# A decoder layer on one core: TensorE steps in their neighbours' tile shapes, a transposed load of x, and a new order of the joint

## What was changed

- x of self-attention comes to the core already transposed: a second input `xT` (the same values, laid out on the host as features by tokens) is loaded in place of x, and the eight TensorE transposes of a self step go. The split into high and low parts reads SBUF in place of PSUM. The residual still reads x.
- Five kinds of TensorE steps get other shapes. The bias products get 128 rows with zeros below the three. The last tile of the down product gets 128 rows, the lower 64 of them zeros on both sides. The row maxima are transposed once, 128 by 128, where it was four times, 128 by 32, and are moved in 64 rows of 128 in place of 16 rows of 512. In cross-attention the product over the last 26 keys is four products 32 columns wide, where it was one product 128 columns wide. Six zero products are added once, as filling.
- The orders of the loop and of the joint are new on all engines, and with them the order of the two shared PSUM banks. `tail_exps` waits for one more signal.

```diff
-        bias3 = sb("bias3", [3, 2, HID], BF16)
-        ones3 = sb("ones3", [3, P], BF16)
+        bias3 = sb("bias3", [P, 2, HID], BF16)
+        ones3 = sb("ones3", [P, P], BF16)
...
-        for uses in ((("k", s + 2, 1), ("q", s + 2, 1), ("out", s - 1, 2)),
-                     (("v", s + 2, 1), ("v", s + 2, 0), ("y", s - 2, 1)),
-                     (("x", s + 3, 0),),
-                     (("out", s - 1, 3), ("heads", s - 1, 0), ("heads", s - 1, 1)),
-                     (("out", s, 0), ("y", s - 1, 0)),
-                     (("max", s + 1, 0), ("x", s + 3, 1)),
-                     (("out", s, 1), ("q", s + 3, 0)),
-                     (("k", s + 3, 0),)):
...
+        for uses in ((("k", s + 2, 0), ("k", s + 2, 1), ("q", s + 2, 1)),
+                     (("out", s - 1, 2), ("v", s + 2, 1), ("v", s + 2, 0)),
+                     (("y", s - 2, 1), ("x", s + 3, 0), ("out", s - 1, 3)),
+                     (("heads", s - 1, 0),),
+                     (("heads", s - 1, 1), ("out", s, 0), ("y", s - 1, 0)),
+                     (("max", s + 1, 0), ("x", s + 3, 1), ("out", s, 1)),
+                     (("q", s + 3, 0),),
+                     ()):
+            order += [u for u in uses if 0 <= u[1] < NS and (u[0] not in "kv" or u[1] % NCHUNK == 0)
+                      and (u[0] != "x" or is_cross(u[1]))]
...
+        xT_in = xtok.rearrange("p t n -> p (t n)").rearrange("p (k n) -> p k n", k=KT)
...
-                if s >= 1:
+                if s >= 1 and is_cross(s - 1):
                     sp.wait_ge(*filled(("x", s - 1, 0)))
                     sp.wait_ge(*filled(("x", s - 1, 1)))
+                elif s >= 1:
+                    sp.wait_ge(A.x_lo.sem, A.x_lo.at(2 * s))
+                if not is_cross(s):
+                    sp.dma_start(xT_in[:, :, :], t["xT"][s].rearrange("(k p) n -> p k n", p=P)).then_inc(A.x_in.sem, 16)
+                    return
...
-                    sp.dma_start(q_rows[s % 3][at:at + 2, :, :], nm_rows[s % 2][2 * PAIRS * j:2 * PAIRS * (j + 1), :]
+                    sp.dma_start(q_rows[s % 3][at:at + 2, :, :], nm_rows[s % 2][TILE * j:TILE * (j + 1), :]
...
+            def x_ready(s):
+                if is_cross(s):
+                    pe.wait_ge(*emptied(("x", s, 0)))
+                    pe.wait_ge(*emptied(("x", s, 1)))
+                else:
+                    pe.wait_ge(A.x_lo.sem, A.x_lo.at(2 * s + 2))
...
-                for tt in range(TILES):
-                    last = nc.tensor.transpose(bank_of(use).bitcast(BF16)[0:4 * PAIRS, tt * P:(tt + 1) * P],
-                                               nm_tok[s % 2][:, tt, :, :, :].rearrange("p j h g -> p (j h g)"),
-                                               identb[:, :])
-                last.then_inc(fill_of(use), 1)
+                nc.tensor.transpose(bank_of(use).bitcast(BF16)[:, 0:P],
+                                    nm_tok[s % 2][:, :, :, :, :].rearrange("p j h g t -> p (j h g t)"),
+                                    identb[:, :]).then_inc(fill_of(use), 1)
...
-                    nc.tensor.matmul(ps_o[:, :], vx_blk[par][:, grp, :], pr[1][:, 2, :],
-                                     start=False, stop=True, skip_group_check=True).then_inc(A.o_ps.sem, 1)
+                    for h in range(4):
+                        head = slice(32 * h, 32 * h + 32)
+                        last = nc.tensor.matmul(ps_o[head, :], vx_blk[par][:, grp, head], pr[1][:, 2, :],
+                                                start=False, stop=True, skip_group_check=True)
+                    last.then_inc(A.o_ps.sem, 1)
...
+                            if r < P:
+                                last = nc.tensor.matmul(bank[r:P, at:at + P], zeros[:, :], identb[:, :],
+                                                        start=True, stop=True)
...
-                tiles = [(a, P if a < FFT - 1 else FFR) for a in range(FFT)]
-                split_matmul(ps_y[:, 0:HID], [(hT_hi[0:r, a, :], hT_lo[0:r, a, :]) for a, r in tiles],
-                             [(wdT[0][0:r, a, :], wdT[1][0:r, a, :]) for a, r in tiles],
+                split_matmul(ps_y[:, 0:HID], [(hT_hi[:, a, :], hT_lo[:, a, :]) for a in range(FFT)],
+                             [(wdT[0][:, a, :], wdT[1][:, a, :]) for a in range(FFT)],
...
+                    nc.tensor.matmul(ps_h[FFR:P, (FFT - 1) * P:FFT * P], zeros[:, :], identb[:, :], start=True, stop=True)
...
+                act.wait_ge(A.o_ps.sem, A.o_ps.at(max(0, s * GROUPS + g // 2 - 1)))
...
-                nc.scalar.copy(xT_hi[:, k, :], bank_of(use)).then_inc(A.x_hi.sem, 1)
+                nc.scalar.copy(xT_hi[:, k, :], bank_of(use) if is_cross(s) else xT_in[:, k, :]).then_inc(A.x_hi.sem, 1)
...
+                else:
+                    nc.vector.tensor_tensor(xT_lo[:, k, :], xT_in[:, k, :], xT_hi[:, k, :], ALU.subtract
+                                            ).then_inc(A.x_lo.sem, 1)
...
+                high, low = [nm_tok[s % 2][:, :, i, :, :].rearrange("p j g t -> p t j g") for i in range(2)]
+                nc.gpsimd.tensor_copy(high, maxima).then_inc(A.nm_split.sem, 1)
...
             weigh(NS - 2, 2)
+            scores(NS - 1, 0)
             project_out(NS - 3, 2)
-            scores(NS - 1, 0)
-            cross_tail(NS - 1, 1)
-            transpose_heads(NS - 2, 0)
             transpose_weight(NS - 1, 3)
             project_out(NS - 3, 3)
+            transpose_out(NS - 2, 2)
             scores(NS - 1, 1)
             weigh(NS - 2, 3)
             scores(NS - 1, 2)
+            cross_tail(NS - 1, 1)
+            transpose_out(NS - 2, 3)
+            transpose_heads(NS - 2, 0)
...
```

More of the change, by code:

```diff
@@ L118, in middle_uses @@
     for s in range(-3, NS - 1):
-        for uses in ((("k", s + 2, 1), ("q", s + 2, 1), ("out", s - 1, 2)),
-                     (("v", s + 2, 1), ("v", s + 2, 0), ("y", s - 2, 1)),
-                     (("x", s + 3, 0),),
-                     (("out", s - 1, 3), ("heads", s - 1, 0), ("heads", s - 1, 1)),
-                     (("out", s, 0), ("y", s - 1, 0)),
-                     (("max", s + 1, 0), ("x", s + 3, 1)),
-                     (("out", s, 1), ("q", s + 3, 0)),
-                     (("k", s + 3, 0),)):
[L127 to L130, removed]
+        for uses in ((("k", s + 2, 0), ("k", s + 2, 1), ("q", s + 2, 1)),
[8 more added lines that the diff above has]
+                      and (u[0] != "x" or is_cross(u[1]))]
+    order += [("y", NS - 3, 1), ("out", NS - 2, 2), ("out", NS - 2, 3), ("heads", NS - 2, 0), ("heads", NS - 2, 1),
+              ("out", NS - 1, 0), ("out", NS - 1, 1), ("y", NS - 2, 1), ("y", NS - 2, 0), ("out", NS - 1, 2),
+              ("heads", NS - 1, 0), ("out", NS - 1, 3), ("heads", NS - 1, 1), ("y", NS - 1, 0), ("y", NS - 1, 1)]
     return {use: (n % 2, n // 2) for n, use in enumerate(order)}
@@ L265, in build_program @@
         nmax = [sb(f"nmax{c}", [P, TILES, 2, PAIRS]) for c in range(NCHUNK)]
-        nm_tok = [sb(f"nm_tok{i}", [P, TILES, 2, 2, PAIRS], BF16) for i in range(2)]
-        nm_rows = [sb(f"nm_rows{i}", [4 * PAIRS, CHUNK], BF16) for i in range(2)]
+        nm_tok = [sb(f"nm_tok{i}", [P, 2, 2, PAIRS, TILES], BF16) for i in range(2)]
+        nm_rows = [sb(f"nm_rows{i}", [4 * PAIRS * TILES, P], BF16) for i in range(2)]
         oT_raw = [sb(f"oT_raw{i}", [P, CHUNK]) for i in range(2)]
@@ L377, in __init__ @@
                 self.row_max = sig("vector", "row_max", 1)
+                self.x_lo = sig("vector", "x_lo", 2)
                 self.o_rsum = sig("vector", "o_rsum", 1)
@@ L717, in _ @@
                 load_x(s + 4)
-                move_v(s + 2)
+                store_quant(s - 3)
                 store(s - 2)
-                store_quant(s - 3)
+            load_res(tile(1))
             load_residual(NS - 2)
+            load_fx(tile(0))
+            store_quant(NS - 4)
             load_fx(tile(1))
-            load_fx(tile(0))
+            load_fx(tile(2))
+            load_fx(tile(4))
             store(NS - 3)
-            store_quant(NS - 4)
             load_fx(tile(3))
+            load_fx(tile(5))
             load_residual(NS - 1)
-            load_res(tile(1))
-            load_fx(tile(2))
             store_quant(NS - 3)
[L731 to L734, removed]
+            load_res(tile(0))
             load_fx(tile(7))
+            load_res(tile(2))
+            store_quant(NS - 2)
             load_fx(tile(6))
-            load_res(tile(0))
-            store_quant(NS - 2)
             store_out(tile(1))
             store_out(tile(0))
+            store(NS - 1)
+            store(NS - 2)
             load_res(tile(3))
             store_quant(NS - 1)
-            load_res(tile(2))
             def all_stored():
@@ L1123, in _ @@
                         cross_tail(s, g)
+                        project_k(s + 2, 0)
                         weigh(s - 1, 2)
                         rows(1)
+                        scores(s, g)
                         first_tail(s, g)
```

(225 more changed lines are left out.)

305 lines of the change are left out of this document (104 added, 201 removed).

## The program it belongs to

```python
def fp4_linear(x, w):                       # blocks of 16 along the last axis
    return jnp.einsum('bsk,nk->bsn', fp4_quant_dequant(x), fp4_quant_dequant(w))

x = _layernorm(x + self_attention(x))       # 16 heads of 16; windows of 256 queries
x = _layernorm(x + cross_attention(x, ctx)) # 16 heads of 16; 154 keys, biases on q, k, v and output
gate, y = fp4_linear(x, w_gate), fp4_linear(x, w_up)       # 256 -> 704
x = _layernorm(x + fp4_linear(_silu(gate) * y, w_down))    # 704 -> 256
```

## Where the time went without the edit

| what | value |
|---|---|
| time, median of 3 runs | 781.11 us (778.87 to 789.72) |
| the profiled execution | 786.79 us, its span 785.1 us |
| TensorE (PE) busy | 688.6 us, 88% of the span |
| VectorE (DVE) busy | 593.9 us, 76% |
| ScalarE (ACT) busy | 502.7 us, 64% |
| GpSimd (POOL) busy | 415.6 us, 53% |
| chain that ended last, by engine | PE 52%, DVE 13%, DMA 12%, issue 9%, ACT 6% |

### One profiled run, no edit

How to read it: one execution, slowest core, us unless ns; L and a number is a source line. 1 busy time by engine, 2 the same in 40 slices (tenths; PEclk the granted TensorE clock), 3 DMA queues, 4 the chain that set the end, 5 groups by cost and what they waited for, 6 DMA issues and landing times.

```text
span 785.1 us, 17014 instructions
## 1 busy us (share of the span) xinstructions
PE 688.6 (88%) x5958; PEld 407.6 (52%) x5958; DVE 593.9 (76%) x1248; ACT 502.7 (64%) x767; POOL 415.6 (53%) x426
## 2 busy tenths in 40 slices
PE   5368999888988989999989989988759999999984
PEld 3124566555555544445444434445436777777763
DVE  3266688878888789888888978468737888888882
ACT  2115677756876775765776776977545777777762
POOL 4602334335444353161052373467977888888883
PEclk9669899999999899999999989999788999999997
DMA  3637366367457447527527431322111111112111
GB/s 112 127 68 172 81 126 127 100 116 154 117 109 143 115 74 141 139 58 134 141 55 162 124 57 54 121 77 95 47 61 56 60 54 60 60 60 60 60 41 34
DMA packets 83661, 73.63 MB, mean 94 GB/s; under 512 B 13321, under 2 KB 82953, under 8 KB 83468
## 3 DMA queue, kind: packets, MB, share of 16 engines
q1 hardware_dynamic: 82732, 72.37, 38.8%
q10 hardware_dynamic: 864, 0.39, 0.2%
HBM read 45.26 MB, written 26.85 MB: 92 GB/s over the span
## 4 chain that ended last, share of the span: by engine, by line
PE 52%; DVE 13%; DMA 12%; issue 9%; ACT 6%; SPq 4%; POOL 3%; POOLq 0%; DVEq 0%; ACTq 0%
PE psum L762 10%; PE psum L763 9%; PE psum L764 9%; DMA area_b<-q_d 7%; DVE nmax L1770 4%; PE psum L1096 3%; PE psum L862 3%; SPq L620 3%; DMA q_d<-q_lo 2%; PE psum L957 2%; PE psum L955 2%; PE psum L980 2%; PE psum L902 1%; ACT area_f L1445 1%; PE psum L897 1%
## 5 line engine op out<-in xcount | busy, mean ns | idle before, releaser
L1770 DVE TENSOR_REDUCE nmax<-psum 128x2 f32<-128x308 f32 (+4 forms) x368 | 206.4, 603 | 67.8 <-PE psum L870 42.6
L1399 ACT ACTIVATE area_f<-psum 128x1024 f32<-128x1024 f32 x128 | 131.7, 1029 | 60.6 <-PE psum L897 31.6
L2161 POOL TENSOR_SCALAR_AFFINE_SELECT area_f<-area_f 128x1024 f32<-128x1024 f32 x64 | 75.5, 1181 | 115.0 <-ACT area_f L1399 114.5
L762 PE MATMUL psum<-w_f,fT_hi 128*128 128x352 bf16 x256 | 80.9, 316 | 5.6 <-DVE area_f L1868 5.5
L763 PE MATMUL psum<-w_f,fT_hi 128*128 128x352 bf16 x256 | 80.8, 315 | 0.0
L764 PE MATMUL psum<-w_f,fT_lo 128*128 128x352 bf16 x256 | 80.8, 315 | 0.0
L2171 POOL CAST nm_tok<-nmax 128x64 bf16<-128x64 f32 x16 | 3.8, 237 | 139.5 <-DVE nmax L1770 86.7
L762 PE MATMUL psum<-w_hi,hT_hi 128*128 128x256 bf16 x192 | 56.1, 292 | 18.0 <-DVE area_f L1887 16.8
L862 PE MATMUL psum<-k_rows,area_b 48*128 48x256 bf16 (+3 forms) x512 | 43.3, 244 | 26.9 <-DMA area_b<-q_d 20.2
L1417 ACT COPY oT_raw<-psum 128x512 f32<-128x512 f32 x64 | 37.5, 586 | 38.6 <-PE psum L957 25.0
L1408 ACT ACTIVATE area_f<-psum 128x512 f32<-128x512 f32 x96 | 57.4, 598 | 6.1 <-PE psum L922 4.8
(11 more groups left out here) (204 smaller groups left out, 1866.1 us busy)
## 6 DMA issues: line engine op xcount, KB each, us to landing
area_b<-q_d SPq DMA_DIRECT2D x96, 128.0 KB, 5.1
area_f<-x_d SPq DMA_DIRECT2D x16, 512.0 KB, 3.9
area_f<-in_x SPq DMA_DIRECT2D x8, 512.0 KB, 3.8
q_d<-q_hi SPq DMA_DIRECT2D x16, 256.0 KB, 3.0
q_d<-q_lo SPq DMA_DIRECT2D x16, 256.0 KB, 3.3
area_f<-in_x SPq DMA_DIRECT2D x16, 256.0 KB, 4.1
x_d<-area_f SPq DMA_DIRECT2D x16, 256.0 KB, 3.7
x_d<-area_f SPq DMA_DIRECT2D x8, 512.0 KB, 3.0
```

The costliest lines, as they stand in the source:

```text
L762: nc.tensor.matmul(out, wh, xh, start=start and i == 0, stop=False)
L1399: nc.scalar.activation(probs[g % 4][:, 0:2, :], ps_t[:, 0:2, :], ACT.Exp).then_inc(A.probs.sem, 1)
L1770: nc.vector.tensor_reduce(nmax[s % 2][:, tt, j, g0:g0 + np_], ps[:, j, 0:np_ * wide].rearrange("p (g n) -> p g n", n=wide), X, ALU.max, ne ...
L2161: nc.gpsimd.affine_select(diagonal, diagonal, [[0, 4], [SPAN, 2], [0, 2], [1, SPAN]], ALU.is_ge, 0.0, base=0, channel_multiplier=-1).then_ ...
```

## A guess before measuring

The prediction took TensorE to bound most of the kernel. Its savings summed to about 26 us, of which two thirds, 17 us, were counted as reaching the end, for 763 us, with a range of 747 to 779.

## On the chip

Faster: a run takes 1.1% less time than it did.

| what | before | after |
|---|---|---|
| time, median of 20 runs each, same chip | 785.03 us (778.87 to 792.2) | 779.06 us (768.85 to 787.15) |
| ratio after to before, 95% interval | | 0.989 (0.9858 to 0.9922) |
| the profiled execution, its span | 786.79 us, 785.1 us | 781.83 us, 780.1 us |
| median granted clock of TensorE over these runs after | | 0.929 (0.921 to 0.941) |

The change makes the kernel 1.1% faster by this ratio, about 8.6 us, where 2.3% had been forecast; the medians differ by 6.0 us, 0.8%.

What follows compares the result with a forecast made beforehand.

Steps and rivals of the forecast that it cites:

- The new order of the joint: Where the last attention step meets the FFN, TensorE idles 12 of 80 us; new order may bring or take a few us.
- The sum on TensorE: All savings of TensorE's steps together: about 26 us, two thirds of it, 17 us, counted as reaching the end.
- The transposes of x: Half of 128 f32 transposes go, at about 0.11 us from start to start; with edges some 8 us.
- The down product: In the FFN, going in and out of the 64-row shape costs about 0.18 us a tile, 32 tiles: 6 us.
- The four narrow products for the last 26 keys: In cross-attention they take about as long as one wide (1.00 us against 1.06), an edge saved: 2 us.
- the bias products: 32 products with shape edges of 0.20 us in and 0.21 us out: about 5 us.
- the transposes of the row maxima: Three of four a step go, with the edges about 0.35 us a step: 5 to 6 us.
- The other side: Attention loop held by VectorE, ScalarE and DMA chains; savings idle, TensorE behind late results: about 790 us.

## Review

### Why the prediction was right in direction and wrong in size

The kernel got 1.1% faster; forecast were 763 us, 2.3% less than the 781.11 us of before. The main cause of the gap is one line in the DMA queue's list: `move_v`, four DMAs of 6.5 KB that hold the queue for 3.6 us before each batch of cross-attention, now stands in front of the DMAs that bring the rows of q and k for the next scores. TensorE's waits at the first scores of those four steps grew from 3.2 us in all to 18.2. With that line alone back in its old place the change takes 0.9648 of the time before (0.956 to 0.9736) in place of 0.989, and the four waits add up to 6.5 us; with that line alone moved in the kernel before, that becomes 1.1% slower (0.7 to 1.5%).

- **"The new order of the joint may bring a few us or take them."** This is the step that failed. The prediction took the new orders as a matter of the joint alone (the stretch where the last attention step ends while the FFN starts), and put them at nothing in its forecast. But the diff reorders the loop, too, and the DMA queue's list in it, and there a single swap sits on the way q -> DRAM -> rows of q -> scores, which ends last at the start of a step. In the old orders, shapes and transposed x took 0.9792 of the time before (16.4 us less): all new orders together took about 1% of the time back. The joint itself did bring a few us: from the last exponential to the end the profiles show 260.0 us with these shapes in the old orders and 254.9 with the new ones (256.1 with `move_v` put back).
- **The sum on TensorE, 26 us, two thirds of it at the end, 17 us.** As a total it was right: busy time fell by 23.7 us, and without the reordering 16.4 us came through (11 to 22). That is in part luck: one term came to nothing, another was over twice its price, and the two thirds had been worked out from no row.
- **The transposes of x, 8 us.** They were the largest term, and alone they gave nothing (ratio 1.0003, 0.9965 to 1.0042). The prediction had called TensorE the bound of self-attention because it was busy for 247 of 270 us; that share did not make its time the end's time. Why this saving is lost stays open: in the one profile the waits at the first scores did not grow.
- **The down product, 6 us.** Measured alone: 4.9 us (2 to 7.8), and 0.13 us less from tile to tile, where 0.18 us had been reckoned. This was the stretch with TensorE busy for all 120 us, and the saving came through.
- **The four narrow products for the last 26 keys, 2 us; the bias products, 5 us; the transposes of the row maxima, 5 to 6 us.** For the narrow products the timelines give more: a group of cross-attention's weighing took 2.06 us before (423.04 to 425.10) and 1.85 us after (433.81 to 435.66). Of the 32 groups 13 took 1.96 us before and most others 2.05 or 2.06, so it is about 5 us of TensorE's time. Of the bias products' edges the 0.20 us on the way in is gone and most of those on the way out are not; the maxima keep TensorE busy for 4.0 us, 6.8 before. These shapes were not run alone. By difference (16.4 less 4.9 less 0) they hold about 11 us of the gain, give or take 7, if the effects add up.
- **The other side, "the attention loop is held by chains through VectorE, ScalarE and DMA".** This was given as the way to a slower kernel of 790 us. It was half of what happened: the loop is held at the start of a step by the DMA queue, and the new order put TensorE behind it. In the profiles the attention up to its last exponential became 5.7 us longer, and the joint with the FFN 10.7 us shorter, which outweighed that.

A rival was that the residual's load, which stands in front of q's rows and waits for a store, sets when they come. With it moved behind them (and `move_v` put back) the waits at the first scores of the last eleven steps fell from 20.6 to 15.0 us, so it may have a share in them, though a TensorE that comes later there also waits less. But the kernel took 793.43 us, 4.5% longer than with `move_v` put back alone: TensorE then waited 20 us in all for shared banks that the late residual addition held. What lengthened the wait at the first scores of step 6 (1.69 us before, 6.35 after, 5.34 with `move_v` put back, 3.02 with the shapes in the old orders) stays open.

### What to carry to other kernels

Read a reordering of a DMA queue like a reordering of an engine: look for what the start of a step waits for, and for every DMA that comes ahead of it ask how long it takes to issue and who needs it so early. Price TensorE's savings stretch by stretch: where it was busy without a gap the saving came through (the down product, 4.9 us), and where it was busy for 247 of 270 us one was worth nothing (the transposes of x). A change that mixes shapes with orders wants one run with the shapes alone: here that run told that the gain was there, 16.4 us, and that the orders had taken about half of it back.

### What the runs showed of the hardware that was not expected

- Four small DMAs of 6.5 KB each, in 26 partitions, took 3.5 to 4.3 us to issue, nearly all of them 0.8 to 1.0 us each. Most of those that bring the rows of q, 128 KB each, took 0.42 to 0.45 us. The Trainium skill, "DMA: Bandwidth & Descriptors", section "Issuing engines are not separate DMA queues", calls the time to initiate a DMA usually small relative to the DMA itself. In this chain the issues of four DMAs in a row were not small beside the one that waited behind them: 3.64 us of issuing stood in front of 5.59 us of landing.
- TensorE's granted clock was lower after the change. From 65 to 438 us it was 0.98 before, 0.94 after, 0.95 with `move_v` put back and 0.95 with the shapes in the old orders, always a mixture of its two levels, 0.50 and 1.00. Over whole executions its median was 0.938 in 19 runs of the kernel before, 0.929 after, and 0.94 in the four runs each of the other two. Behind the wait of 5.93 us the profile after has 0.74 for 10 us; behind those of 3.41 and 3.44 us it has 0.83 and 0.71:

```profile
256.00:262.00 6.00, 0.14 (x4) 0.17 (x6) 1.15 (x3) 0.99 (x1) 3.66 (x6) 0.86 0.94 97
262.00:272.00 10.00, 9.51 (x88) 5.25 (x86) 6.36 (x12) 7.64 (x13) 2.57 (x3) 0.74 0.23 73
...
382.00:392.00 10.00, 9.53 (x76) 4.00 (x77) 7.27 (x15) 7.04 (x11) 0.00 (x0) 0.83 0.23 74
442.50:452.00 9.50, 9.17 (x68) 4.16 (x69) 6.37 (x12) 6.19 (x11) 5.30 (x3) 0.71 0.19 60
```

  With `move_v` put back, the 10.5 us behind the first wait, 3.12 us (254.5 to 265), have 0.67, so there the shorter wait did not save the clock. In the steps of the last two, where the waits are 0.76 and 0.88 us, it did stay at 1.00:

```profile
366.00:376.00 10.00, 8.79 (x83) 4.42 (x82) 9.55 (x22) 6.51 (x11) 2.20 (x6) 1.00 0.51 102
424.00:434.00 10.00, 8.34 (x75) 3.63 (x73) 9.50 (x18) 8.48 (x14) 8.19 (x9) 1.00 0.12 17
```

- Executions of one kernel on one core spread by 2% and more (768.85 to 787.15 us after the change), the longer ones mostly at a lower mean granted clock (0.941 and 0.923 for these two).
